# Query and expert weights loaded during the dense layer, and GpSimd's bias and weight remainders moved behind the quantised queries, in a four-stage transformer kernel

## The diff under test

The loads of wq and bq are issued once keys and values are plain, into the space where the key and value weights lay. The loads of the expert weights e1raw are issued after the key transposes, once both halves of the values are rounded, into a region that begins where the key's and value's working tiles lay. ScalarE rounds wq at j = 24 of the dense layer, not at the norm after it, and GpSimd then makes its remainder. GpSimd's bias add and its seven remainders of the later weights wait for the second half of the quantised queries (`q_ready` of 2).

```diff
--- before.py
+++ after.py
@@ -220,6 +220,7 @@
         tab = place("A", "tab", [P, 2, T], FP32)
         df = [place("A", f"df{n}", [P, HALF], FP32) for n in range(2)]
         dst = [place("A", f"dst{n}", [P, HALF], FP32R) for n in range(2)]
+        at["O"] = at["K"]
         kraw = place("K", "kraw", [P, NT, D], FP32)
         vt = place("K", "vt", [P, NK, T], FP32)
         kmax = place("K", "kmax", [P, NT * HEADS], FP32)
@@ -229,6 +230,10 @@
 
         at["B"] = base
         kT = place("B", "kT", [P, HEADS // 2, T], BF16)
+        wqraw = place("B", "wqraw", [P, NK, D], FP32)
+        wqh = place("B", "wqh", [P, NK, D], FP32R)
+        wql = place("B", "wql", [P, NK, D], FP32R)
+        bqb = place("B", "bqb", [P, D], FP32)
         at["P"] = at["B"]
         qraw = place("B", "qraw", [P, NT, D], FP32)
         qmax = place("B", "qmax", [P, NT, HEADS], FP32)
@@ -247,13 +252,15 @@
         O = place("B", "O", [P, NT, D], FP32)
 
         at["C"] = base + 54 * 1024
-        wqraw = place("C", "wqraw", [P, NK, D], FP32)
-        wqh = place("C", "wqh", [P, NK, D], FP32R)
-        wql = place("C", "wql", [P, NK, D], FP32R)
+        e1raw = place("O", "e1raw", [P, NE, 2, HID], FP32)
+        e1 = place("C", "e1", [P, NE, 2, HID], FP32R)
+        e2 = place("C", "e2", [P, NE, 2, LAT], FP32R)
+        e2raw = place("C", "e2raw", [P, NE, LAT], FP32)
+        assert at["C"] <= at["O"] - NE * 2 * HID * 4
+        at["C"] = at["O"]
         wpraw = place("C", "wpraw", [P, NK, D], FP32)
         wph = place("C", "wph", [P, NK, D], FP32R)
         wpl = place("C", "wpl", [P, NK, D], FP32R)
-        bqb = place("C", "bqb", [P, D], FP32)
         bpb = place("C", "bpb", [P, D], FP32)
         swraw = place("C", "swraw", [P, NK, 2, HID], FP32)
         swh = place("C", "swh", [P, NK, 2, HID], FP32R)
@@ -272,11 +279,6 @@
         wul = place("C", "wul", [P, D], FP32R)
         biasb = place("C", "biasb", [P, NE], FP32)
 
-        e1 = place("C", "e1", [P, NE, 2, HID], FP32R)
-        e2 = place("C", "e2", [P, NE, 2, LAT], FP32R)
-        e1raw = place("C", "e1raw", [P, NE, 2, HID], FP32)
-        e2raw = place("C", "e2raw", [P, NE, LAT], FP32)
-
         at["D"] = base
         xlh = place("D", "xlh", [P, T], FP32R)
         xll = place("D", "xll", [P, T], FP32R)
@@ -425,14 +427,19 @@
             load(cps[0][:, :, :], cpw[2], "cp_in2")
 
             sp.wait_ge(S["kv_plain"], 8)
+            load(wqraw[:, :, :], wq.rearrange("(k p) n -> p k n", p=P), "wq_in")
+            load(bqb[:, :], row(bq, D), "wq_in")
             sp.wait_ge(S["k_ready"], 3)
             for t in range(NT):
                 sp.dma_start_transpose(kT[:, :, t * P:(t + 1) * P],
                                        wide[:, t, :, :].rearrange("p h w -> p (h w)")).then_inc(S["k_turned"], 16)
 
+            sp.wait_ge(S["v_round"], 2)
+            for n in range(2):
+                for m, w in ((0, rwg_t), (1, rw1_t)):
+                    load(e1raw[n * LAT:(n + 1) * LAT, :, m, :], w, "e1_in")
+
             sp.wait_ge(S["residual"], 2)
-            load(wqraw[:, :, :], wq.rearrange("(k p) n -> p k n", p=P), "wq_in")
-            load(bqb[:, :], row(bq, D), "wq_in")
             load(wpraw[:, :, :], wp.rearrange("(k p) n -> p k n", p=P), "moe_in")
             load(bpb[:, :], row(bp, D), "moe_in")
             load(swraw[:, :, 0, :], swg_t.rearrange("(k p) n -> p k n", p=P), "moe_in")
@@ -444,9 +451,6 @@
                 load(wuraw[n * LAT:(n + 1) * LAT, :], wup_t, "moe_in")
             load(biasb[:, :], row(biases, NE), "moe_in")
             load(e2raw[:, :, :], rw2_t, "moe_in")
-            for n in range(2):
-                for m, w in ((0, rwg_t), (1, rw1_t)):
-                    load(e1raw[n * LAT:(n + 1) * LAT, :, m, :], w, "e1_in")
 
             for t in range(NT):
                 sp.wait_ge(S["q_ready"], t // 4 + 1)
@@ -536,11 +540,10 @@
                 pool.tensor_tensor(kg, kg, k_part(part), ALU.subtract).then_inc(S["k_steps"], 1)
 
 
-            pool.wait_ge(S["residual"], 2)
-            pool.wait_ge(S["k_ready"], 3)
             pool.wait_ge(S["wq_high"], 1)
             pool.tensor_tensor(wql[:, :, :], wqraw[:, :, :], plain(wqh[:, :, :]), ALU.subtract).then_inc(S["wq_low"], 1)
 
+            pool.wait_ge(S["q_ready"], 2)
 
             pool.wait_ge(S["norm_ready"], 12)
             pool.wait_ge(S["norm_rest"], 12)
@@ -654,15 +657,15 @@
                         if layer > 1:
                             root(layer)
                         normalise_rest(layer)
-                        if layer == 2:
-                            act.wait_ge(S["wq_in"], 32)
-                            copy(wqh[:, :, :], wqraw[:, :, :], "wq_high")
                     norm_highs(entry)
                     if q == 3 and layer == 0:
                         late_constants()
                         controls(0)
                 elif kind in ("z", "gu"):
                     j = entry[1]
+                    if j == 24:
+                        act.wait_ge(S["wq_in"], 32)
+                        copy(wqh[:, :, :], wqraw[:, :, :], "wq_high")
                     gates(j, n, ACT.Silu)
                     if 0 < j < 16:
                         highs(j - 1)
```

## The computation

```python
x = x + _L0_xattn_ref(_layernorm(x), tok, ctx, ctx, ctx)      # 4 experts picked by token id, masked
x = x + _L0_ffn_ref(_layernorm(x), gate_cp, up_cp, down_cp)   # dense layer, weights from splines
x = x + _L1_xattn_ref(_layernorm(x), ctx, Wq, bq, Wkv, bkv, Wp, bp)
x = x + _L1_ffn_ref(_layernorm(x), ...)                       # shared expert + 16 routed experts, top 8

def _L1_xattn_ref(x, cond, Wq, bq, Wkv, bkv, Wp, bp):
    q = (x @ Wq + bq).reshape(1, B * N, H, hd)                # 1024 tokens, 16 heads of 16
    kv = (cond @ Wkv + bkv).reshape(1, -1, 2, H, hd)
    ...
    q = _fq_sym(q * scale, axis=-1)                           # x / s rounded, s = max|x| / 127
    k = _fq_sym(k, axis=-1)
    v = _fq_sym(v, axis=2)
    attn = softmax(einsum('bhqd,bhkd->bhqk', q, k))
    attn = _fq_unsigned(attn, axis=-1)
    out = einsum('bhqk,bhkd->bhqd', attn, v)
    return out.reshape(B, N, C) @ Wp + bp
```

## The kernel as it stood

| | before |
|---|---|
| median of 3 runs | 510.94 us (510.53 to 514.01) |
| profiled execution | 512.31 us |
| its span | 510.5 us |
| busy PE / DVE / ACT / POOL | 416.1 / 400.5 / 318.5 / 241.1 us |
| the chain that ended last | PE 27%, DVE 26%, DMA 15%, POOL 13%, ACT 11%, issue 7% |

### Its profile

One profiled execution on the slowest core, in us unless ns is written; L12 is line 12 of the kernel. 1 busy time (PEld: TensorE's weight loads), 2 busy tenths in 40 slices (PEclk: granted clock), 3 DMA queues, 4 the chain that ended last, 5 costly groups with the idle time before them and its releaser, 6 DMA issues.

```text
span 510.5 us, 7374 instructions
## 1 busy us (share of the span) xinstructions
PE 416.1 (82%) x2556; PEld 257.0 (50%) x2556; DVE 400.5 (78%) x555; ACT 318.5 (62%) x523; POOL 241.1 (47%) x270
## 2 busy tenths in 40 slices
PE   1677889597999947069999999999999669899985
PEld 1566778586878837012222323322222458566664
DVE  5799998638683377979988989999898376599994
ACT  3545552551222236069988989999888734799971
POOL 1756652402530004814555555655555730299980
PEclk9989999977999998555555555555555577999998
DMA  8711000000008019778788867778886600244432
GB/s 291 310 35 49 1 1 1 0 0 2 0 1 157 9 44 214 138 147 138 137 142 150 135 134 151 145 138 141 150 135 134 104 0 2 88 165 150 143 121 82
DMA packets 130693, 52.15 MB, mean 102 GB/s; under 512 B 119120, under 2 KB 127184, under 8 KB 130016
## 3 DMA queue, kind: packets, MB, share of 16 engines
q1 hardware_dynamic: 130656, 51.68, 46.0%
HBM read 21.19 MB, written 1.11 MB: 44 GB/s over the span
## 4 chain that ended last, share of the span: by engine, by line
PE 27%; DVE 26%; DMA 15%; POOL 13%; ACT 11%; issue 7%; SPq 0%; ACTq 0%; DVEq 0%; POOLq 0%
DVE smax L1035 8%; DMA pT<-pu 7%; ACT pu L722 6%; PE psum L1144 6%; DMA wb<-router_rows 6%; PE psum L1145 6%; PE psum L1299 5%; PE psum L1146 5%; POOL hp L588 5%; POOL pT L382 5%; DVE pl L805 3%; PE psum L1164 3%; DVE prod L845 3%; POOL smax L371 3%; ACT ph L596 2%
## 5 line engine op out<-in xcount | busy, mean ns | idle before, releaser
L722 ACT ACTIVATE pu<-psum,smax,qs 128x1024 uint16<-128x1024 f32 (+1 forms) x128 | 153.7, 1203 | 33.4 <-DVE smax L371 16.2
L1035 DVE TENSOR_REDUCE smax<-psum 128x1 f32<-128x1024 f32 x128 | 156.7, 1224 | 19.8 <-PE psum L1299 15.5
L1299 PE MATMUL psum<-kT,qT 48*128 48x512 bf16 x256 | 131.6, 617 | 30.6 <-DMA qT<-wide 17.0
L1284 PEld LDWEIGHTS psum<-vint,pT 128*128 128x128 f16 x1024 | 37.2, 106 | 103.6 <-issue 98.7
L382 POOL CAST pT<-word 128x1024 uint16<-128x1024 uint8 x64 | 66.3, 1037 | 17.4 <-DMA word<-pu 13.7
L588 POOL TENSOR_TENSOR hp<-hp,wb 128x512 f32<-128x512 f32 x32 | 50.8, 1611 | 33.9 <-DMA wb<-router_rows 33.5
L371 POOL TENSOR_SCALAR smax<-smax,nqs 128x1 f32<-128x1 f32 x120 | 32.1, 267 | 73.3 <-DVE smax L1035 69.5
L1284 PE MATMUL psum<-vint,pT 128*128 128x16 bf16 x1024 | 48.4, 177 | 4.4 <-POOL pT L382 3.6
L805 DVE TENSOR_TENSOR pl<-prod,ph 128x512 fp32r<-128x512 f32 x32 | 38.9, 1216 | 15.1 <-ACT ph L596 15.1
L596 ACT ACTIVATE ph<-prod 128x512 fp32r<-128x512 f32 x32 | 20.2, 632 | 40.6 <-DVE prod L845 39.8
L845 DVE TENSOR_TENSOR prod<-gate_s,psum 128x512 f32<-128x512 f32 x34 | 23.1, 679 | 27.8 <-PE psum L1146 15.7
(11 more groups left out here) (201 smaller groups left out, 911.8 us busy)
## 6 DMA issues: line engine op xcount, KB each, us to landing
wb<-router_rows SPq DMA_DIRECT2D x16, 512.0 KB, 3.6
cps<-in_cpw SPq DMA_DIRECT2D x3, 1024.0 KB, 12.4
X<-in_x SPq DMA_DIRECT2D x2, 512.0 KB, 4.0
craw<-in_ctx_t SPq DMA_DIRECT2D x1, 1024.0 KB, 7.8
tab<-in_table SPq DMA_DIRECT2D x1, 1024.0 KB, 10.4
side<-in_upper SPq DMA_DIRECT2D x1, 1024.0 KB, 14.4
e1raw<-in_rwg_t SPq DMA_DIRECT2D x2, 512.0 KB, 10.6
e1raw<-in_rw_t SPq DMA_DIRECT2D x2, 512.0 KB, 9.7
```

What stands on the lines that cost most here:

```text
L722: act.activation(counts(g), slot(g), ACT.Exp, bias=smax[g % 4][:, 1:2], scale=qs[:, t, h:h + 1], accum_out=zsum[h % 3][:, t:t + 1]).then_i ...
L1035: dve.reduce_max(smax[g % 4][:, 0:1], slot(g), AX.X).then_inc(S["reduced"], 1)
L1284: mm = pe.matmul(mixed[h % 2][:, t * HD:(t + 1) * HD], p[:, c * P:(c + 1) * P], vint[:, c, h * HD:(h + 1) * HD], start=c == 0, stop=c == N ...
L1299: mm = pe.matmul(slot(g)[:, b * HALF:(b + 1) * HALF], qT[rows, h // 2, t * P:(t + 1) * P], kT[rows, h // 2, b * HALF:(b + 1) * HALF], star ...
```

## Measured

Faster: a run takes 0.66% less time than it did.

The changed kernel took 508.1 us (median of 13 runs; lowest 506.35) where the kernel before took 510.53 us beside it: ratio 0.9934, 95% interval 0.9913 to 0.9954, or about 3.4 us less. The forecast was 509.2 us, 1.7 us less. Three of the 13 executions, the first profiled one among them (span 512.6 us, the loss in the expert stage), were slow ones of 514 to 517 us, which the ratio leaves out, so that it shows more than the two medians do.

A forecast was written before the change was run, and what follows sets the result against it. From last query product to first attention score the chain of waits runs through VectorE, slowed by GpSimd. 510.9 - 3.2 + 1.5 = 509.2 us, range 506.5 to 511.6.

The forecast's parts named there:

- The price of the held rows: VectorE's query scale and negation, held beside GpSimd, give back 2.7 us; longer rows behind them half a microsecond: about 3.2 us.
- The early loads take nothing off the path: Queries begin when normalised tiles are drained, later than the wq remainder; expert weights are wanted only after attention: no gain.
- 1.5 us given back in the first attention steps: Deferred GpSimd work, 11 to 14.5 us long, holds five or six of VectorE's eight small offsets: 1.5 us lost.
- The second half "gives nothing, whatever VectorE does with it": Second half's query quantisation on VectorE gains nothing, since the first scores wait for the first transposes to land.

## Afterwards

### Why the prediction was right, and which term missed

The forecast was 1.7 us less, and the kernel took 3.4 us less. The range (506.5 to 511.6 us) also held the time of the kernel before, so the time alone says little for the mechanism; the steps below do. The queries are quantised by VectorE in two halves, each turned by four DMA transposes, and the first scores wait for the first four.

**The main cause.** VectorE's scale rows on the path (the query scale, its negation and the rows behind them) were held by the GpSimd rows beside them, the first two until such a row ended, and the new wait keeps GpSimd silent there. From the start of the query scale to the first half's quantised copy VectorE took 7.96 us before and 4.33 us after, 3.63 us less; in the same two traces attention (186.94 us) and all behind it (105.10 and 105.00 us) kept their lengths. With GpSimd's wait as the only edit the kernel took 507.49 us against 511.25 us (ratio 0.9924, 0.9901 to 0.9946), as much less as the whole change gave (0.9934, 0.9913 to 0.9954); with the loads early but no wait it took 511.68 us (1.0012, 0.9989 to 1.0036).

**The price of the held rows: right for the two scales, too small for the rest.** The forecast put the scale qs and its negation nqs (128x128) at 1.98 and 1.19 us down to 0.23 us, 2.7 us together; both took 0.23 us. It allowed half a microsecond for the rows behind them. They gave 0.9: the multiply went from 1.66 to 1.24 us, the copy from 1.09 to 0.69 us, the small scale from 0.34 to 0.24 us.

**Not the DMA writes.** In the kernel before, GpSimd's rows and the arriving expert weights both met the scale. With only GpSimd's wait added, the DMA engines moved 214 GB/s during the stretch and it was 4.33 us long; with only the loads moved they moved 1 GB/s, and it was 9.23 us long.

**The early loads take nothing off the path: right to the resolution of the runs.** The stretch from the residual to the scale was 16.47 us before and 16.16 us after; with GpSimd's wait alone 16.32 us, with the early loads alone 15.87 us. These tenths lie within the scatter: in a kernel that is the changed one up to the scale (it has small extra operations in attention) the stretch took 17.0 us.

**The step that missed: 1.5 us given back in the first attention steps.** In the first eight attention steps VectorE computes a small offset (128x1) that is on the chain. The forecast took it that the deferred GpSimd work would hold five or six of these as it had held the scale. That work ran for 11.5 us, to 220.97, so that four offsets began beside it, and none was held: they took 0.21 us, in steps of 1.38 us, as before. With this term at nothing the forecast is 3.2 us less, where 3.4 us were measured. The runs show the width of the operation as the reason, for `tensor_scalar` rows and with one execution for each probe. A negation of 128x128 placed right behind an offset took 1.33 us, to the end of GpSimd's row, and 0.22 us when GpSimd was idle. One of 128x8 took 0.46 us against 0.16 us, again to the end of a row. One of 128x1 took 0.14 us in the middle of a GpSimd row. The Trainium skill says (VectorE: DVE Perf Modes, Mode 2×_2P) that a `tensor_scalar` from SBUF to SBUF can read one tensor through both ports when its outermost dimension longer than one is even (or odd and equal in source and destination), and (SBUF — State Buffer, Who interferes with whom) that such an operation and a GpSimd operation exclude each other for a whole instruction, whichever begins first. The held rows of 128 and 8 elements agree. An operand of 128x1 has no dimension longer than one; that it therefore stays out of that mode is my reading of the rule, and the 0.14 us row agrees with it.

**The second half "gives nothing, whatever VectorE does with it": right for this change, too strong as a rule.** The first scores waited for the queue: it issues a transpose every 1.37 us, the fourth began 4.1 us after the first, and it landed 3.4 us later. The queue comes to the second half about 5.5 us after it began. In the changed kernel that half was ready at 209.42, 2.9 us before its turn. With GpSimd released by the first half already, the kernel took 511.15 us (ratio 0.9985, 0.9959 to 1.001), and the gain was gone. There the second half's rounding took 4.87 us and the copy 1.63 us, the half was ready 2.2 us after its turn, TensorE waited 2.72 us at the fifth step, and attention was 2.5 us longer. That is the greater part of the 3.5 us between this kernel and the changed one; the rest is not explained. So the wait for both halves is needed, and the slack is about 3 us.

### What to carry to other kernels

Where rows of VectorE and GpSimd overlap, compare each VectorE row with one of the same form and shape beside an idle GpSimd, and look whether its end falls on the end of a GpSimd row; if so, the difference is a price that moving GpSimd's work gives back. Move that work to a stretch in which VectorE reduces from PSUM or works on one element per partition, as in these attention steps, not just to a later one: starting the same work 3 us earlier made it meet other rows and lengthened the stretch by 1.3 us. A transfer queue that issues piece by piece gives the producer of the later pieces slack, but only as much as the issues take.

### What the runs showed of the hardware that was not expected

- A VectorE `tensor_scalar` of 128x1 from SBUF passes beside a GpSimd row (0.14 us and 0.21 us); 128x8 is already held (0.46 us against 0.16 us).
- The holding works both ways. GpSimd's remainder of wgs (128x32) took 1.24 us where it began behind VectorE's multiply of two SBUF tensors in the kernel before, and 0.25 us in the changed one; the bias add took 5.41 us where it began 0.16 us after such a multiply had begun, and 4.49 to 4.59 us otherwise. The Trainium skill (SBUF — State Buffer, Who interferes with whom) has both: two SBUF inputs on VectorE collide with a GpSimd operation that reads SBUF, and the one that begins first goes through.
- Reductions from PSUM on VectorE are not held: 1.21 to 1.23 us beside GpSimd's rows and without them.
- Nor is every wide VectorE row that works in SBUF: the reductions to qmax (128x512) took 0.69 us beside GpSimd's bias add and without it, and the reciprocal (128x128) 0.94 us beside GpSimd's remainders and 0.95 us without. So width alone does not decide; the kind of operation does too. From the kernel with the loads early and no wait:

```profile
197.20 4.59 POOL L550 TENSOR_TENSOR X<-X,bpb 128x2048 f32<-128x2048 f32 x1 [45.66 <-DMA e2raw<-in_rw_t]
...
199.73 0.69 DVE L983 TENSOR_REDUCE qmax<-qraw 128x32 f32<-128x512 f32 x1
...
204.18 0.72 POOL L555 TENSOR_TENSOR s2l<-s2raw,s2h 128x256 fp32r<-128x256 f32 x1
204.23 0.94 DVE L992 RECIPROCAL qrs<-qs 128x128 f32<-128x128 f32 x1
```
